# An attention layer and a gated expert layer on eight cores: the front rebuilt (order of loads, place of the biases, spreading of the queries)

## The chip, the cores and the metric

One Trainium2 chip, all 8 of its cores, one program. The time is device microseconds of the slowest core; less is better. Cores 0 to 3 work on one batch, 4 to 7 on the other, and each core has 256 of the 1024 queries and all keys of its batch.

## The reference

```python
x = L0_attn_x                       # (2, 1024, 128)
xn = (x - mean) / sqrt(var + 1e-5)  # over the last axis
# first layer: 16 heads of 8, rotary
q, k, v = xn @ wq.T + bq, xn @ wk.T + bk, xn @ wv.T + bv
q, k = q * cos + rotate_half(q) * sin, k * cos + rotate_half(k) * sin
a1 = softmax(q @ k.T / sqrt(8)) @ v @ wo.T + bo
# second layer: 8 heads of 128, 8 experts a head, the best two of sigmoid(xn @ sel.T) with normed weights
v2 = sum_e gate_v[e] * (xn @ v_w[h, e]);  q2, k2 = xn @ q_w[h].T, xn @ k_w[h].T
ctx = softmax(q2 @ k2.T / sqrt(128)) @ v2
a2 = sum_{h,e} gate_o[h, e] * (ctx @ o_w[h, e])
return x + a1 + a2
```

## The kernel before, in words

Tokens lie on partitions in 8 tiles of 128 (the core's own 256 queries first, tiles 0 and 1). Products that need full precision are either float32 or split into a rounded high part and a low rest (x_hi, x_lo and so on).

**Front.** SP loads the tokens in two halves of four tiles (L299), then the tables, wqk, wo1 and the first raw_v (L300 to L306); ScalarE's queue loads w_in, the rotary table and, after POOL has blanked b_in_s, the biases (L442 to L445). TensorE turns an identity 28 times as a warm-up (L678). For each half VectorE takes mean and variance (L974, L977), adds eps (L980), ScalarE takes the root (L470), VectorE inverts it and makes one Newton step (L983 to L987) and normalises (L989). TensorE turns the four tiles (L685), ScalarE copies them to xt (L474), TensorE projects them onto keys, queries, values and gate logits (L699), each product followed by a bias product, a row of ones on a partition of one_row times b_in_s (L701). A bank of 1024 columns holds keys and queries of two tiles in its lower half and values and logits in its upper half; three such banks are turned round (st_at, DOUBLES), later the same room serves as three banks of 512 (SINGLES). fill(key) waits until the bank's previous content was read, and st_freed counts that. VectorE rotates queries and keys out of PSUM (L1009 to L1032), ScalarE moves the values (L480), rounds queries and keys into qs and ks (L463, L498), and VectorE subtracts for the low parts (L1047, L1039). A slot of 32 columns a head holds a column for the maximum, the high part, the high or low part again, and zeros. TensorE turns all queries at once (L724), ScalarE copies them to q_turned (L516), and four heads of a group are spread into q_t, one head per copy with the other heads' rows times zero, by head_mask: group 0 by VectorE (L1058), groups 1 to 3 by ScalarE (L453). Keys are turned (L712) and copied to k_t (L502).

**Maxima before the beats.** BEFORE lists, for TensorE, ScalarE and VectorE alike, ten key maxima ("X": two products of 512 columns, L780; one VectorE reduction over 1024 columns, L1121) with other items between them: turned keys of groups 1 and 2 ("K"), the forms wq'wk of the second layer ("F", L734, from k_centred that POOL makes at L353), and projected queries ("Q", L742). After each Q ScalarE rounds the tokens (x_hi at L533, xs_hi at L535). The gate logits' exponentials (L526) stand before the list and load another table. Then the maxima are turned (L787) and put into row 0 of each slot of q_t (put_rows, L564).

**Beats.** 32 beats (4 groups of heads by 8 key tiles) follow, each with four score products (L936), exponentials (L614, two halves), and the products with the values one beat later (L921); beside each stands one more key maximum and other work (BESIDE), among it the gates in 13 parts on VectorE. POOL splits x_lo and xs_lo behind x_hi (L365, L366). The second layer's eight steps follow the beats and are not touched by the change.

Every engine takes its instructions in program order, so a wait holds everything queued behind it on that engine.

Of the kernel before, what the change touches and what calls it, by code (L numbers as in the profile page):

```python
# [47 lines left out]
DOUBLES, SINGLES = 3, 3  # L48
# [3 lines left out]
WARM = 28  # L52
# [13 lines left out]
def first_layer_fillers():  # L66
# [5 lines left out]
    between = [("K", 1, 0), ("K", 1, 1), ("F", 0), ("F", 1), ("Q", 0), ("K", 2, 0), ("Q", 1), ("K", 2, 1)]  # L72
# [46 lines left out]
def number_fills():  # L119
# [4 lines left out]
    def count(item):  # L124
        if item[0] in "XBVMNOCD":
            d[item] = len(d)
        if item[0] in "KFQSAT":
            st[item] = len(st)

    for k in range(2):  # L130
        st["x", k] = len(st)
        for t in range(k * NT // 2, (k + 1) * NT // 2, 2):
            st["in", t] = len(st)
    st["queries"] = len(st)
    single = len(st)
    for k in range(2):
        count(("K", 0, k))
# [13 lines left out]
    return d, st, single  # L151


D_AT, ST_AT, ST_SINGLE = number_fills()


def st_room(n):


    return max(n - SINGLES + 1, ST_SINGLE) if n >= ST_SINGLE else n - DOUBLES + 1  # L160
# [9 lines left out]
REST_COLS = 1 + E2 + P  # L170


def build(nc, x, w_in, wo_t, b_in, turns, rest_in, wqk, wv, wo, out):
# [6 lines left out]
    def sem(name):  # L180
# [11 lines left out]
    head_mask = sb(common, "head_mask", [P, GH])  # L192
    rest_s = sb(common, "rest_s", [P, REST_COLS])
    rs_b, rank_s, bo_s = rest_s[:, 0:1], rest_s[:, 1:1 + E2], rest_s[:, 1 + E2:]
# [22 lines left out]
    q_turned = sb(front, "q_turned", [P, NG, QS])  # L217
    w_in_s = sb(front, "w_in_s", [P, W_IN])
    b_in_s, one_row = sb(front, "b_in_s", [P, 3 * P]), sb(front, "one_row", [P, P])
# [3 lines left out]
    rstd, newton = sb(front, "rstd", [P, NT]), sb(front, "newton", [P, NT])  # L223
    front_bytes = 4 * (2 * NT * D + NT * W_IN + NT * P + (NT + NQ) * NH1 * SLOT + NG * QS + W_IN + 4 * P
                       + 2 * NT * HD1 + NT * 10)
# [38 lines left out]
    def st_at(n):  # L264
        if n >= ST_SINGLE:
            at = (n - ST_SINGLE) % SINGLES * HALF
            return psum[:, at:at + HALF]
        return psum[:, n % DOUBLES * WIDE:(n % DOUBLES + 1) * WIDE]
# [6 lines left out]
    ident_made, blanks_made, mask_made = sem("ident_made"), sem("blanks_made"), sem("mask_made")  # L275
    var_made, sqrt_made, xn_made = sem("var_made"), sem("sqrt_made"), sem("xn_made")
# [163 lines left out]
    def _(act):  # L440
# [44 lines left out]
        for t in range(0, NT // 2, 2):  # L485
            move_projected(t)
# [804 lines left out]
```

## Time and profile before

| what | value |
|---|---|
| median of three runs (lowest to highest) | 287.09 us (286.97 to 287.84) |
| profiled execution, its own time | 286.95 us |
| its span on the slowest core (6) | 285.1 us |
| spans of all cores | 281.9 to 285.1 us |
| busy on core 6: PE, DVE, ACT, POOL | 268.2, 214.3, 158.9, 159.7 us |

The time of the profiled execution is the one to set a sum against; its span is the time from the first to the last instruction of core 6. Engines: PE is TensorE's matmul part, PEld its weight loads, DVE is VectorE, ACT ScalarE, POOL GpSimd. A float32 product shows as two records. The rows further down are all of core 6 where no other core is named.

### The profile page before, as it was taken

To read this page: it belongs to the slowest core of one execution; us is meant where nothing else is said; L and a number is where in the kernel's file an instruction comes from. 1 tells how busy PE (TensorE), PEld (TensorE's weight loads), DVE (VectorE), ACT (ScalarE), POOL (GpSimd) and SP (SyncE) were. 2 spreads that over 40 slices of the span, in tenths; PEclk is the share of its full clock that TensorE was granted. 3 is DMA by queue.
4 is the path that set the end of the run, shared out by engine and by line. 5 is a ranking of instruction groups with operands and counts; after the bars stand their busy time and mean duration, and the time that the engine had idled before them with its cause. 6 is when DMAs were issued, how large, how long until landed. Compare 5 with 4: busy or idle time off the path is not lost.

```text
span 285.1 us, 4570 instructions; the slowest of 8 cores (281.9 to 285.1 us)
## 1 busy us (share of the span) xinstructions
PE 268.2 (94%) x1540; PEld 209.2 (73%) x1540; DVE 214.3 (75%) x620; ACT 158.9 (56%) x386; POOL 159.7 (56%) x116
## 2 busy tenths in 40 slices
PE   7699697999999899999999999999999999999982
PEld 7588475555565556787888888888888888888871
DVE  1746786999867344576888888888888888789476
ACT  1127986886876875663563663653753653552700
POOL 5030447030530355179859859859759759639870
PEclk9799997999999999999999999999999999999998
DMA  6600000002000020222012021022022002001000
GB/s 165 195 3 0 0 0 2 1 2 74 2 0 0 2 75 0 76 75 74 3 74 74 2 76 74 0 76 74 0 77 74 0 3 74 0 1 73 3 0 18
DMA packets 3480, 10.84 MB, mean 38 GB/s; under 512 B 385, under 2 KB 898, under 8 KB 3330
## 3 DMA queue, kind: packets, MB, share of 16 engines
q1 hardware_dynamic: 3168, 10.23, 11.0%
q10 hardware_dynamic: 290, 0.33, 0.4%
q8 instruction: 12, 0.20, 0.3%
q14 instruction: 10, 0.08, 0.1%
HBM read 10.43 MB, written 0.13 MB: 37 GB/s over the span
## 4 chain that ended last, share of the span: by engine, by line
PE 77%; ACT 6%; DVE 5%; POOL 4%; issue 4%; DMA 3%; POOLq 0%; DVEq 0%; ACTq 0%
PE psum L765 14%; PE psum L767 14%; PE psum L766 13%; PE psum L936 7%; PE psum L868 7%; PE psum L921 6%; PE psum L780 4%; PE psum L829 2%; PE psum L699 2%; ACT q_t L564 2%; DMA x_all<-in_x 2%; POOL p_sum L418 2%; PE psum L701 2%; DVE acc L1146 1%; DVE max_pad L1121 1%
## 5 line engine op out<-in xcount | busy, mean ns | idle before, releaser
L578 ACT ACTIVATE prod<-psum,gates 128x128 f32<-128x128 f32 x192 | 54.6, 371 | 47.4 <-PE psum L767 47.4
L1146 DVE SCALAR_TENSOR_TENSOR v_f<-psum,gates,v_f 128x128 f32<-128x128 f32 x256 | 69.5, 342 | 6.5 <-PE psum L767 6.5
L765 PE MATMUL psum<-wv_hi,x_hi 128*128 128x512 f32 x128 | 57.0, 445 | 1.1 <-ACT q_t L564 1.1
L767 PE MATMUL psum<-wv_lo,x_hi 128*128 128x512 f32 x128 | 50.5, 395 | 0.0
L766 PE MATMUL psum<-wv_hi,x_lo 128*128 128x512 f32 x128 | 50.4, 393 | 0.0
L1121 DVE TENSOR_REDUCE max_pad<-psum 128x1 f32<-128x1024 f32 x32 | 38.4, 1216 | 9.4 <-PE psum L780 9.2
L614 ACT ACTIVATE prob<-psum 128x512 f32<-128x512 f32 x64 | 34.6, 597 | 15.4 <-PE psum L936 15.1
L371 POOL TENSOR_TENSOR wv_lo<-raw_v,wv_hi 128x1024 fp32r<-128x1024 f32 x8 | 19.2, 2398 | 39.0 <-ACT wv_hi L544 29.7
L1144 DVE TENSOR_SCALAR v_f<-psum,gates 128x128 f32<-128x128 f32 x64 | 19.5, 347 | 26.2 <-PE psum L767 26.1
L1146 DVE SCALAR_TENSOR_TENSOR acc<-psum,go,acc 128x128 f32<-128x128 f32 x128 | 34.6, 343 | 1.4 <-PE psum L767 0.6
L401 POOL TENSOR_TENSOR part<-prod 128x768 f32<-128x768 f32 x16 | 29.4, 1836 | 10.3 <-ACT prod L578 10.3
L868 PE MATMUL psum<-prob,v_f 128*128 128x256 f32 x128 | 32.5, 379 | 0.0
L418 POOL TENSOR_TENSOR p_sum<-prob 128x1024 f32<-128x1024 f32 x8 | 19.5, 2438 | 22.4 <-ACT prob L636 16.8
L765 PEld LDWEIGHTS psum<-wv_hi,x_hi 128*128 128x128 f32 x128 | 24.2, 189 | 7.9 <-DVE go L1185 1.9
L636 ACT ACTIVATE prob<-psum 128x512 f32<-128x512 f32 x32 | 19.2, 608 | 18.5 <-PE psum L767 18.1
L936 PEld LDWEIGHTS psum<-q_t,k_t 128*128 128x128 f32 x128 | 18.2, 195 | 14.4 <-ACT prob L614 5.9
L767 PEld LDWEIGHTS psum<-wv_lo,x_hi 128*128 128x128 f32 x128 | 24.0, 188 | 5.7
L936 PE MATMUL psum<-q_t,k_t 128*128 128x256 f32 x128 | 25.4, 317 | 2.0 <-ACT q_t L564 1.8
L766 PEld LDWEIGHTS psum<-wv_hi,x_lo 128*128 128x128 f32 x128 | 24.2, 189 | 4.0
L868 PEld LDWEIGHTS psum<-prob,v_f 128*128 128x128 f32 x128 | 23.7, 189 | 3.7
L780 PE MATMUL psum<-k_t,q_t 128*128 128x512 f32 x64 | 22.2, 430 | 1.2 <-ACT k_t L502 0.7
L1173 DVE TENSOR_REDUCE m_pad<-psum 128x1 f32<-128x1024 f32 x16 | 19.5, 1220 | 3.8 <-PE psum L829 3.8
(154 smaller groups left out, 482.5 us busy)
## 6 DMA issues: line engine op xcount, KB each, us to landing
raw_v<-in_wv SPq DMA_DIRECT2D x8, 512.0 KB, 3.3
raw_o<-in_wo SPq DMA_DIRECT2D x8, 512.0 KB, 3.3
wqk_s<-in_wqk SPq DMA_DIRECT2D x1, 1024.0 KB, 9.8
x_all<-in_x SPq DMA_DIRECT2D x2, 256.0 KB, 5.7
w_in_s<-in_w_in ACTq DMA_DIRECT2D x1, 256.0 KB
out<-acc SPq DMA_DIRECT2D x1, 128.0 KB, 1.7
rest_s<-in_rest_in SPq DMA_DIRECT2D x1, 68.5 KB, 6.1
turns_s<-in_turns ACTq DMA_DIRECT2D x1, 64.0 KB, 6.4
```

What stands on the lines that cost most here:

```text
L401: ins = pool.tensor_tensor(part2[:, :, :, :], prod[:, ts, 0:2, :], prod[:, ts, 2:4, :], ALU.add)
L418: ins = pool.tensor_tensor(p_sum[:, :], prob[:, slots[0], :], prob[:, slots[1], :], ALU.add)
L578: ins = act.activation(prod[:, t, e, :], bank[:, e * P:(e + 1) * P], ACT.Copy, scale=gates[:, col:col + 1])
L614: act.activation(prob[:, b % PROBS, k * HALF:(k + 1) * HALF], drain(("beat", b, k)), ACT.Exp, scale=SCALE1).then_inc(st_freed, 1)
L765: pe.matmul(bank, l_hi, r_hi, start=True, stop=False)
L766: pe.matmul(bank, l_lo, r_hi, start=False, stop=False)
L767: return pe.matmul(bank, l_hi, r_lo, start=False, stop=True)
L780: ins = pe.matmul(bank[:, cols], q_t[:, g, j, t * P:(t + 1) * P], k_t[:, g, cols], start=True, stop=True)
L868: ins = pe.matmul(pv[:, 0:QS], v_f[s % 2][:, t, :], prob[:, (2 * s + k // 2) % PROBS, at:at + QS], start=t == 0, stop=t == NT - 1)
L936: ins = pe.matmul(bank[:, c * QS:(c + 1) * QS], k_t[:, g, t * P:(t + 1) * P], q_t[:, g, 2 * k + c, :], start=True, stop=True)
L1121: ins = dve.tensor_reduce(max_pad[:, g, t, j, 0:1], d_at(n), AX_X, ALU.max)
L1146: ins = dve.scalar_tensor_tensor(out=outs[side], in0=src, scalar=g, in1=outs[side], op0=ALU.mult, op1=ALU.add)
```

## The change

SP loads tokens, then w_in, and everything else after w_in has landed. TensorE's warm-up has 24 turns instead of 28, followed by three one-row bias products into the banks of keys and queries, which now have banks of their own (keys_at); the products of the tokens are added to them. Values have no bias in the front: bv is added to the turned output of the first layer. Values of tiles 4 to 7 ("I") are projected among the maxima. The root is taken of 4 (var + eps) and the Newton step is written with fewer operations behind the root. POOL fills q_t with zeros, and the queries are turned group by group and copied from PSUM, each head's 32 rows alone, with no mask; group 3 ("G") is done in beat 2. x_hi, xs_hi are rounded in beats 1 and 2; the table load and exponentials of the logits stand after ("K", 2, 0).

```diff
-WARM = 28
+WARM = 24
...
-    between = [("K", 1, 0), ("K", 1, 1), ("F", 0), ("F", 1), ("Q", 0), ("K", 2, 0), ("Q", 1), ("K", 2, 1)]
+    between = [("I", 4), ("I", 6), ("K", 1, 0), ("K", 1, 1), ("F", 0), ("F", 1), ("Q", 0), ("K", 2, 0), ("Q", 1), ("K", 2, 1)]
...
-    for b, item in ((5, ("K", 3, 0)), (8, ("K", 3, 1)), (11, ("Q", 2)), (14, ("Q", 3))):
+    for b, item in ((2, ("G", 3)), (5, ("K", 3, 0)), (8, ("K", 3, 1)), (11, ("Q", 2)), (14, ("Q", 3))):
...
+FRONT = [("I", 0), ("I", 2), ("G", 0), ("K", 0, 0), ("K", 0, 1)]
...
+    keys_at = [psum[:, 3 * HALF:5 * HALF], psum[:, 5 * HALF:6 * HALF]]
+    tokens_at = [psum[:, 6 * HALF:7 * HALF], pv]
...
+        sp.dma_start(w_in_s[:, :], w_in).then_inc(w_loaded, 16)
+
+        sp.wait_ge(w_loaded, 16)
         sp.dma_start(rest_s[:, :], rest_in).then_inc(tables_loaded, 16)
...
+        pool.wait_ge(xn_made, 2)
+        pool.memset(q_t[:, :, :, :].bitcast(F32), 0.0).then_inc(zeros_made, 1)
         pool.memset(max_pad[:, :, :, :, :], 0.0).then_inc(blanks_made, 1)
...
-        pool.wait_ge(q_spread, GH)
+        pool.wait_ge(k_lo_made, 2)
         pool.wait_ge(wqk_loaded, 16)
...
-        act.dma_start(w_in_s[:, :], w_in).then_inc(w_loaded, 16)
+        act.dma_start(b_in_s[0:1, :], b_in.rearrange("(a n) -> a n", a=1)).then_inc(b_loaded, 16)
...
+        def spread(g, bank):
+
+            rows_of = [slice(j * SLOT, (j + 1) * SLOT) for j in range(GH)]
+            for j in range(GH):
+                ins = act.activation(q_t[rows_of[j], g, j, :], bank[rows_of[j], 0:QS], ACT.Copy)
+            return ins
+
+        def spread_wide():
+
+            act.wait_ge(q_turned_wide, 1)
+            for j in range(GH):
+                rows = slice(j * SLOT, (j + 1) * SLOT)
+                ins = act.activation(q_t[rows, 1:3, j, :], pv[rows, :].rearrange("p (g n) -> p g n", g=2), ACT.Copy)
+            ins.then_inc(q_spread_wide, 1)
...
+        for k in range(2):
+            find_roots(k)
+            move_tokens(k)
+        move_projected(0)
+        round_queries()
+        move_projected(2)
...
         round_keys(0)
-        act.activation(q_turned[:, :, :].rearrange("p g n -> p (g n)"), drain("queries"), ACT.Copy).then_inc(st_freed, 1)
+        act.wait_ge(zeros_made, 1)
+        spread(0, drain(("G", 0))).then_inc(st_freed, 1)
         round_keys(1)
         for k in range(2):
             move_keys(0, k)
...
+        spread_wide()
...
-            if item[0] == "Q":
-                round_tokens(item[1])
+            if item == ("K", 2, 0):
+                find_chances()
         put_rows(0)
...
-            if b == 3:
-                round_tokens(2)
+            if 1 <= b <= 3:
+                round_tokens(b - 1)
...
+            row = b_in_s[0:1, KEY:width].rearrange("p (a n) -> p a n", a=1).broadcast_to([1, copies, width])
+            pe.matmul(bank[:, 0:copies * width], one_row[0:1, :], row, start=True, stop=False)
...
         keep_warm(WARM)
...
+        pe.wait_ge(b_loaded, 16)
+        pe.wait_ge(bias_put, 1)
+        put_bias(keys_at[0][:, 0:HALF], NQ, QRY + P)
+        put_bias(keys_at[0][:, HALF:WIDE], NT // 2 - NQ, QRY)
+        put_bias(keys_at[1], NT // 2, QRY)
...
+        turn_tokens(0)
+        keep_warm(4)
+        project_keys(0)
+        turn_tokens(1)
+        project_values(0)
+        project_keys(1)
+        project_values(2)
...
-        keep_warm(12)
-
+        keep_warm(6)
         pe.wait_ge(q_hi_made, 2)
         pe.wait_ge(q_lo_made, 1)
-        bank = fill("queries")
...
+        pe.wait_ge(blanks_made, 1)
+        turn_queries(0, fill(("G", 0))).then_inc(st_filled, 1)
+        pe.wait_ge(x_moved, 2)
+        turn_queries(1, pv)
+        turn_queries(2, pv[:, QS:2 * QS]).then_inc(q_turned_wide, 1)
...
+        turn_keys(0, 0)
+        keep_warm(6, tokens_at[0])
+        turn_keys(0, 1)
...
-            dve.tensor_scalar(var, var, EPS, None, ALU.add).then_inc(var_made, 1)
...
+            then(dve.tensor_scalar(w, var, EPS, 4.0, ALU.add, ALU.mult))
+            then(dve.reciprocal(w, w))
             dve.wait_ge(sqrt_made, k + 1)
...
+            mark(dve.reciprocal(r, s))
+            then(dve.tensor_tensor(z, s, w, ALU.mult))
+            then(dve.tensor_tensor(r, r, z, ALU.add))
...
-            dve.tensor_copy(xo_t[:, :], d_at(n)[:, 0:QS]).then_inc(d_freed, 1)
+            dve.tensor_scalar(xo_t[:, :], d_at(n)[:, 0:QS], bv_s[:, 0:1], None, ALU.add).then_inc(d_freed, 1)
```

## Rows read from the trace of the kernel before

**Rows 1.** The page: chain that ended last, share of the span by engine

```profile
PE 77%; ACT 6%; DVE 5%; POOL 4%; issue 4%; DMA 3%; POOLq 0%; DVEq 0%; ACTq 0%
```

**Rows 2.** Timeline of PE: start us, us, engine, line, tiles [idle before <-releaser]

```profile
1.53 5.95 PE L678 MATMUL psum<-ident 128*128 128x128 f32 x28 [1.53 <-POOL ident L332]
9.85 0.66 PE L685 MATMUL psum<-ident,xn 128*128 128x128 f32 x4 [2.37 <-DVE xn L989]
...
29.30 0.73 PE L780 MATMUL psum<-k_t,q_t 128*128 128x512 f32 x2 [0.69 <-ACT k_t L502]
...
42.33 0.38 PE L787 MATMUL psum<-ident,max_pad 128*128 128x128 f32 x2
44.34 1.02 PE L936 MATMUL psum<-q_t,k_t 128*128 128x256 f32 x4 [1.62 <-ACT q_t L564]
...
59.59 1.04 PE L936 MATMUL psum<-q_t,k_t 128*128 128x256 f32 x4 [0.20 <-ACT q_t L564]
```

**Rows 3.** Timeline of DVE up to the first beat

```profile
5.92 0.87 DVE L974 BATCH_NORM_STATS2 stats<-x_all 128x6 f32<-128x128 f32 x4 [5.92 <-DMA x_all<-in_x]
...
7.24 0.17 DVE L980 TENSOR_SCALAR mv<-mv 128x4 f32<-128x4 f32 x1
...
8.69 1.11 DVE L989 TENSOR_SCALAR xn<-x_all,mv,rstd 128x128 f32<-128x128 f32 x4
...
15.95 0.42 DVE L1009 TENSOR_TENSOR q_turned<-psum,turns_s 128x256 f32<-128x256 f32 x1 [2.17 <-PE psum L701]
...
22.24 0.43 DVE L1047 TENSOR_TENSOR qs<-tok,qs 128x256 fp32r<-128x256 f32 x1 [2.82 <-ACT qs L463]
...
24.83 0.69 DVE L1039 TENSOR_TENSOR ks<-tok,ks 128x512 fp32r<-128x512 f32 x1
...
30.14 4.69 DVE L1121 TENSOR_REDUCE max_pad<-psum 128x1 f32<-128x1024 f32 x4 [1.21 <-PE psum L780]
36.90 7.08 DVE L1121 TENSOR_REDUCE max_pad<-psum 128x1 f32<-128x1024 f32 x6 [2.07 <-PE psum L780]
```

**Rows 4.** Stretches: us, busy PE, PEld, DVE, ACT, POOL, PEclk, DMA share, GB/s

```profile
7.06:10.47 3.41, 1.04 (x10) 0.80 (x9) 2.93 (x17) 0.20 (x1) 0.00 (x0) 1.00 0.93 266
10.47:13.89 3.42, 3.40 (x11) 2.58 (x10) 2.80 (x16) 0.80 (x2) 0.24 (x1) 0.50 0.39 143
13.89:44.60 30.71, 25.43 (x173) 21.94 (x172) 20.04 (x35) 21.55 (x37) 10.74 (x7) 1.00 0.01 1
```

**Rows 5.** Timeline of ACT, 24 to 60 us

```profile
29.15 3.41 ACT L453 ACTIVATE q_t<-q_turned,head_mask 128x768 fp32r<-128x768 f32 x4
...
34.60 1.06 ACT L502 ACTIVATE k_t<-psum 128x512 fp32r<-128x512 f32 x2
...
38.73 1.06 ACT L533 ACTIVATE x_hi<-xt 128x1024 fp32r<-128x1024 f32 x1
...
42.75 1.53 ACT L564 ACTIVATE q_t<-psum 1x256 fp32r<-1x256 f32 x4
...
53.15 2.12 ACT L614 ACTIVATE prob<-psum 128x512 f32<-128x512 f32 x4
```

**Rows 6.** The page: DMA issues, KB each, us from issue to landing

```profile
wqk_s<-in_wqk SPq DMA_DIRECT2D x1, 1024.0 KB, 9.8
```

**Rows 7.** Chain of waits, 0 to 60 us: start us, us, what

```profile
14.32 0.43 PE psum L699 x2
...
23.33 1.31 PE psum L678 x12
```

**Rows 8.** Timeline of POOL up to the first beat

```profile
13.65 2.55 POOL L346 MEMSET v_st<- 128x2944 f32 x1 [8.98 <-DVE xn L989]
...
29.02 1.89 POOL L353 TENSOR_TENSOR k_centred<-wqk_s 128x1024 f32<-128x1024 f32 x1 [12.55 <-DVE q_t L1058]
```

**Rows 9.** Timeline of PE on core 0, first and ninth beat

```profile
41.77 0.74 PE L936 MATMUL psum<-q_t,k_t 128*128 128x256 f32 x4 [1.62 <-ACT q_t L564]
...
56.50 1.04 PE L936 MATMUL psum<-q_t,k_t 128*128 128x256 f32 x4 [0.20 <-ACT q_t L564]
```

More of the change, by code:

```diff
@@ L46 @@
 PAIRS = 2
-DOUBLES, SINGLES = 3, 3
+SINGLES = 3
 BEATS = NG * NT
 LEAD = 2
-WARM = 28
+WARM = 24
 ROWS_BEAT = NT - 2
@@ L126, in count @@
             d[item] = len(d)
-        if item[0] in "KFQSAT":
+        if item[0] in "IGKFQSAT":
             st[item] = len(st)
[L130 to L137, printed above, removed]
+    for item in FRONT:
+        st[item] = len(st)
     for item in BEFORE:
@@ L667, in fill, with keep_warm @@
             n = ST_AT[key]
-            wait(pe, st_freed, st_room(n))
-            if key[0] == "in" and key[1] >= NT // 2:
-                pe.wait_ge(k_read, (key[1] - NT // 2) // 2 + 1)
+            wait(pe, st_freed, n - SINGLES + 1)
             return st_at(n)
-        def keep_warm(count):
+        def keep_warm(count, place=pv):
             for _ in range(count):
-                pe.transpose(pv[:, 0:P], ident[:, :], ident[:, :])
-        keep_warm(WARM)
-        for k in range(2):
+                pe.transpose(place[:, 0:P], ident[:, :], ident[:, :])
@@ new lines, in turn_tokens, with project_keys, project_values @@
+            ins.then_inc(x_turned, 1)
+        def project_keys(k):
+            pe.wait_ge(x_moved, k + 1)
+            pe.wait_ge(w_loaded, 16)
+            for t in range(k * NT // 2, (k + 1) * NT // 2):
+                slot, end = key_slot(t)
+                last = t in (NQ - 1, NT // 2 - 1, NT - 1)
+                ins = pe.matmul(slot, xt[:, t * P:(t + 1) * P], w_in_s[:, KEY:end], start=False, stop=last)
+                if last:
+                    ins.then_inc(keys_projected, 1)
+        def project_values(t):
+            end = W_IN if t < NQ else SEL_O
+            bank = fill(("I", t))
+            for c in range(2):
+                at = c * QS
+                ins = pe.matmul(bank[:, at:at + end - VAL], xt[:, (t + c) * P:(t + c + 1) * P], w_in_s[:, VAL:end],
+                                start=True, stop=True)
+            ins.then_inc(st_filled, 1)
@@ L705, in turn_keys, with turn_queries @@
+        turn_tokens(0)
[5 more added lines that the diff above has]
+        project_values(2)
+        def turn_queries(g, bank):
+            for t in range(NQ):
+                ins = pe.transpose(bank[:, t * P:(t + 1) * P], qs[:, t, g * GH:(g + 1) * GH, :].rearrange("p j r -> p (j r)"),
+                                   ident[:, :])
+            return ins
         def turn_keys(g, k):
@@ L1053, in _ @@
             split_keys(c)
-        dve.wait_ge(mask_made, 1)
-        dve.wait_ge(st_freed, ST_AT["queries"] + 1)
-        for j in range(GH):
-            dve.tensor_scalar(q_t[:, 0, j, :], q_turned[:, 0, :], head_mask[:, j:j + 1], None, ALU.mult).then_inc(q_spread, 1)
         def cube(a):
```

172 lines of the change are left out of this document (74 added, 98 removed).

## The prediction

> **What bounds the kernel now.** I read the chain of waits first: TensorE holds 77% of it [rows 1], so from the first beat to the end the kernel goes at TensorE's pace. A change of the front can only move the time at which the first beat starts. On the slowest core, 6, that is 44.34 us [rows 2], in a span of 285.1; 240.8 us follow. Then I read the front engine by engine. VectorE gets its first tokens at 5.92 [rows 3]; projected keys and queries reach it at 15.95, after 2.17 idle, though the tokens were on their way to TensorE at 9.85 [rows 2, 3]: its bank is filled only when the bias products and the value products of both tiles are through as well, up to 13.89 at half the clock [rows 4]. From 29.30, when the first key maximum is computed, to 42.75 ScalarE is the late one: the three masked spreads of queries 1 to 3 (3.41), x_hi and its fellow, and put_rows at the end [rows 5]; VectorE is idle 2.07 before its second run of maxima [rows 3]. The chain therefore changes hands three times before it settles on TensorE.
>
> **Part by part**, on core 6.
>
> *Loads.* w_in leaves ScalarE's queue and goes behind both token halves on SP's; rest, wqk, wo1 and raw_v are held until it has landed. Now it competes with the tokens, 256 KB each. Without it the first half lands between 3.3 (half of the 5.2 us that it now takes, which two equal loads share) and 5.9 (nothing gained); I take 4.3, near the lower end, as part of the time does not shrink with bytes. It is hardly worth choosing, since below 5.6 it is not what TensorE waits for (next step). Behind the new wait stand wqk and raw_v. With w_in in by 7 and 9.8 us for wqk as now [rows 6] it is there by 17.7; POOL wants it at 19.9 at the earliest. Cost 0; with that cover gone, each us goes to F0 and from there to the maxima queued behind it.
>
> *Normalisation.* Between aggregate and xn stand 1.45 us now (7.24 to 8.69): six small VectorE steps and the root [rows 3]. After it two steps (0.4) hide the root and three (0.55) follow: 0.5 saved per half. Tokens to xn_made: 3.9 now, 3.4 then, so 7.7.
>
> *Bias.* 32 bias records become three one-row products of 512, 256 and 512 columns, ahead of the tokens. A float32 product of 256 columns is two records and 0.43 us at the high clock [rows 7], so 1280 columns cost 2.15, or 4.3 at the low one. No row shows a product over one partition; I bound it by 1.1 (one record instead of two) and 4.3 and take 2.15, as the time follows the columns in the rows here. The 28 warm-up transposes take 0.2125 each, twelve later ones 0.109 [rows 2, 7]: the warm-up runs at 1.2 GHz. 24 end at 6.63, the high clock is granted from 7.06 [rows 4], so the bias ends at 6.63 + 0.43 + (2.15 - 0.21) = 9.0. That is later than xn (7.7): the bias has become the bound, and the token turn moves only from 9.85 to 9.0. Copy to xt and first product follow as now (9.85 to 11.29): 10.4.
>
> *Clock.* In 7.06 to 10.47 TensorE was busy 1.04 us and the next 3.42 us were granted 0.50 [rows 4]. With the bias there, that stretch is filled, and the drop at 10.47 goes. The Trainium skill, "TensorE: Matmul & The Clock Gate", Part 4 (PE-mode transpose), says that a transpose does not count as work for the clock. By that rule warm-up and fillers would not raise it, the bias would cost 4.3, and the time would be near 284 (a rival below). The trace disagrees: only transposes ran before the grant of 1.00 at 7.06 [rows 2, 4].
>
> *Projection.* Keys and queries of tiles 0 and 1 take 0.86 (11.3), tiles 2 and 3 0.43. The second root stands behind the copy of the first tokens on ScalarE (10.3), so xn of the second half is ready at 10.5 + 0.55 + 1.1 = 12.2, and VectorE starts to rotate then instead of at 15.95. Its run over queries and four key tiles is 3.47 (15.95 to 22.24 - 2.82): 15.7. q_hi no longer comes late (the 2.82 go), as one value copy stands ahead of it instead of three. The next 2.59 (22.24 to 24.83) are as now: 18.3, against 24.83 [rows 3]. The first split ends at 19.0. ScalarE has rounded the first keys at 17.0, spreads group 0 (four copies of 32 rows; nearest row put_rows, 1.53 for four [rows 5]; four 512-column copies at 0.53 bound it above with 2.1) to 18.55, then rounds the rest: second split 19.25 to 19.95. POOL's zeroing of q_t waits for 12.2 and takes 4096 columns at v_st's 2.55 / 2944 [rows 8], 3.6: 15.8, hidden by 1.2. If a column cost twice that, group 0 would wait until 19.4, 2.4 later, and all behind it; at half of it nothing changes. Turning keys, six fillers and copying end at 21.35; the first maximum starts on TensorE at 21.45 against 29.30, on VectorE at 22.3.
>
> *Maxima.* ScalarE's 3.41 of masked spreads become four copies of 32 x 512: 2.1 by the 0.53 of a full 512-column copy [rows 5], between 1.5 (put_rows) and 3.4 (as now). To 23.5. POOL's k_centred now waits for the key split (19.95), not the spread [rows 8]. Ten maxima at 1.17 (4.69 for four [rows 3]) end at 34.2. TensorE, in order, gets to Q0 after the seventh maximum (29.9), and behind that ScalarE has Q0 1.0, one key copy 0.5, table load and logits 2.0 (32.57 to 34.60, behind the spreads [rows 5]), Q1 1.0, a key copy 0.5 and put_rows 1.5: 6.6, so the first beat starts at about 36.6. VectorE is 2.4 ahead: ScalarE stays the late one, and only after it would the maxima be next. TensorE is idle some 2 us before the first keys are turned, so a clock drop near 20 is possible. It would cost between 0 and 1.7 (half of the 3.42 that a drop lasted [rows 4]); I take 0.4, near the low end, since ScalarE and VectorE pace that stage: 37.0. Gain 7.3.
>
> *Given back in the beats.* x_hi, xs_hi (1.06 each [rows 5]) and the spread of group 3 (1.53) now stand behind the exponentials of beats 1 and 2. Core 0, without a clock drop, goes from first to ninth beat in 14.73, core 6, with one, in 15.25 [rows 2, 9]: 1.84 a beat. ScalarE then needs, to the end of beat 4: 0.6 + 5 x 1.06 (2.12 for two [rows 5]) + 3.65 + the two copies that stand in beat 3 as now (1024 and 512 columns, by the same rows 1.06 and 0.53) = 11.1. With its staging ring of three TensorE waits for the first half of the last pair, so beat 5's second scores start at 10.6, not at 9.2 + 0.4. Bounds of the loss: 0 (VectorE's maxima and gate steps are as late anyway) and 3.65 (all that was moved). I take 1.0, which the working gives.
>
> *Edits at nothing.* Value bias as the scalar of a copy that is made anyway; value products 4 and 6 among the maxima (0.66 each, under VectorE's 1.17, the seven late steps counted above); masks and b_in's blanking gone, off the path; POOL's later blanks, done at 19.9.
>
> **Sum.** Span 37.0 + 240.8 + 1.0 = 278.8. The profiled execution is 1.85 above its span, and 0.14 below the median of the three runs: 280.6.
>
> **Rivals.**
> - *ScalarE pays all.* The 3.65 us moved stay whole, and q-copies of 32 rows cost a little more. For it: ScalarE is late at put_rows both now and then. Against: VectorE, not TensorE, may be what those beats wait for. 280.6 + 2.65 = 283.2, little less than the upper bounds of the spreads would add.
> - *The clock.* The bias at the low clock costs 2.15 more, a further drop before the maxima about 1.3: 284.0. For it: idle 16.9 to 19.1 and 33.3 to 36.6; after the wait of 1.62 the first scores take 1.02 on core 6 and 0.74 on core 0 [rows 2, 9], so a drop follows such a wait. Against: that drop cost only 15.25 - 14.73 = 0.5.
> - *Slower than before: the low clock through the front.* Place: TensorE from 6.6 to 37. Each drop of 3.4 us takes up to 1.7 if every product in it is on the path; four (6.8 against the 6.5 gained) are the point from which it decides, and five give 289.1. For it: the new front leans on fillers of transposes to bridge its waits. Against: from 13.89 to the first beat TensorE is granted 1.00 with 25.43 of 30.71 us busy [rows 4], waits and fillers included.
> - *The change does not do what it says:* the front's loads and bias win nothing since xn was not the bound; that is half true in my own sum. If the landing did count and the bias fitted before it, the token turn would be at 7.8 and the time 279.0, the good end.
>
> **Chances.** Forecast 0.58 (own range 279.3 to 282.2), good end 0.08, ScalarE 0.15, clock 0.12, slower 0.04, and 0.03 that several small losses eat all. A measurement of this kernel tells 0.3% (0.9 us) from no change. So faster 0.93, same 0.03, slower 0.04. The range 278.4 to 283.7 holds the forecast, most of the good end and of the ScalarE case, about 0.8; what it leaves out is mainly the clock case.
>
> **What would show it.** Right: bias products end near 9.0 and token turn right behind; queries' rotation starts near 12.2; first maximum on TensorE at 21 to 22; first beat at 36 to 38; ninth beat 16 after the first; ScalarE without gaps in beats 1 to 4. Wrong: bias at 11 (clock), a gap before F0 whose releaser is a DMA or POOL, first beat after 39, or a first beat at 37 and a ninth later than 54.

## The result, and the profile after

The changed kernel takes 283.79 us (median of five runs), against 287.09 before. The ratio to the kernel before is 0.9868, with a 95% interval of 0.9838 to 0.9898; all ratios below are to that kernel too. A run can fall in a slow state, in which the cores of one die show a lower clock: one of the five (312.5 us) did and counts in no ratio, and on the chip of two runs further down all did, so that from these the beats alone are read, which end before that clock sets in.

The forecast was 280.6, so the gain came, at 3.3 us instead of 6.5, and the median lies 0.09 above the upper end of the range (283.7). The profiled execution took 283.61, its span is 281.8 on core 5, and the cores lie between 280.3 and 281.8. The rows below are of core 5.

From the page: TensorE's share of the chain, and two loads.

```profile
PE 80%; ACT 8%; POOL 4%; issue 4%; DMA 1%; DVE 1%; POOLq 0%; DVEq 0%; ACTq 0%
...
wqk_s<-in_wqk SPq DMA_DIRECT2D x1, 1024.0 KB, 7.8
x_all<-in_x SPq DMA_DIRECT2D x2, 256.0 KB, 4.0
```

TensorE holds 80% of the chain, 77% before [rows 1]. wqk lands 7.8 us after its issue, 9.8 before [rows 6]; nothing waited for it.

TensorE's timeline, to set against [rows 2]:

```profile
1.53 5.38 PE L688 MATMUL psum<-ident 128*128 128x128 f32 x24 [1.53 <-POOL ident L330]
6.84 2.62 PE L693 MATMUL psum<-b_in_s,one_row 1*128 1x512 f32 x6
9.40 0.66 PE L713 MATMUL psum<-ident,xn 128*128 128x128 f32 x4
...
10.74 2.93 PE L722 MATMUL psum<-w_in_s,xt 128*128 128x256 f32 x8 [0.25 <-ACT xt L483]
...
22.87 0.70 PE L824 MATMUL psum<-k_t,q_t 128*128 128x512 f32 x2 [0.73 <-ACT k_t L510]
...
34.51 0.38 PE L831 MATMUL psum<-ident,max_pad 128*128 128x128 f32 x2
38.18 1.22 PE L983 MATMUL psum<-q_t,k_t 128*128 128x256 f32 x4 [3.29 <-ACT q_t L573]
```

The bias products end at 9.46 and the token turn starts right behind, 0.4 later than forecast. The next line is the surprise. 768 columns of float32 products take 2.93 us, where [rows 7] make it 1.3. Then the first key maximum starts at 22.87 (forecast 21.45, before 29.30), the first beat at 38.18 (forecast 37.0, before 44.34), and TensorE has waited 3.29 for it, against 1.62 before.

The reason stands in the stretches (columns as in [rows 4]):

```profile
7.30:10.72 3.42, 3.19 (x14) 1.64 (x13) 1.38 (x10) 0.63 (x2) 0.00 (x0) 1.00 0.50 114
10.72:14.13 3.41, 3.39 (x12) 3.03 (x13) 2.68 (x12) 0.15 (x1) 1.53 (x1) 0.50 0.94 241
...
38.02:41.44 3.42, 3.26 (x12) 2.87 (x12) 1.14 (x2) 1.91 (x5) 0.00 (x0) 0.50 0.00 0
```

From 7.30 to 10.72 TensorE was busy for 3.19 of 3.42 us, and the clock granted next was 0.50, which is 1.2 GHz. Before the change the same happened after a stretch with 1.04 us busy [rows 4]. So how long TensorE was busy does not tell by itself whether the clock is kept. The last line is a second drop, at the first beat.

VectorE, to set against [rows 3]:

```profile
3.81 0.87 DVE L1021 BATCH_NORM_STATS2 stats<-x_all 128x6 f32<-128x128 f32 x4 [3.81 <-DMA x_all<-in_x]
...
6.06 1.11 DVE L1036 TENSOR_SCALAR xn<-x_all,mv,rstd 128x128 f32<-128x128 f32 x4
...
10.97 0.18 DVE L1032 RECIPROCAL rstd<-root 128x4 f32<-128x4 f32 x1 [2.19 <-ACT root L477]
...
12.92 0.42 DVE L1053 TENSOR_TENSOR q_turned<-psum,turns_s 128x256 f32<-128x256 f32 x1 [0.38 <-PE psum L722]
...
18.82 0.69 DVE L1088 TENSOR_TENSOR ks<-tok,ks 128x512 fp32r<-128x512 f32 x1
20.72 0.69 DVE L1088 TENSOR_TENSOR ks<-tok,ks 128x512 fp32r<-128x512 f32 x1 [1.21 <-ACT ks L506]
23.68 11.85 DVE L1164 TENSOR_REDUCE max_pad<-psum 128x1 f32<-128x1024 f32 x10 [2.26 <-PE psum L824]
40.30 1.23 DVE L1164 TENSOR_REDUCE max_pad<-psum 128x1 f32<-128x1024 f32 x1 [4.77 <-PE psum L824]
...
44.83 1.06 DVE L1121 TENSOR_TENSOR oh<-rest,top 128x640 f32<-128x640 f32 x1
...
46.95 1.86 DVE L1123 TENSOR_TENSOR oh<-oh,rest_s 128x640 f32<-128x640 f32 x1
```

Tokens land at 3.81, xn of the first half is made at 7.17 and TensorE comes for it only at 9.40. The second half waits 2.19 for its root, which stands behind the first copy on ScalarE, as forecast. The rotation starts at 12.92 (12.2 forecast), and the second key split waits again. VectorE is then idle 4.77 before its eleventh maximum. The last two lines are gate steps over 640 elements, which take 0.81 where POOL is idle (the run with POOL's splits taken away, below).

ScalarE, to set against [rows 5], and POOL:

```profile
22.67 2.38 ACT L459 ACTIVATE q_t<-psum 32x512 fp32r<-32x512 f32 x4
...
33.16 1.28 ACT L534 ACT_TABLE_LOAD   x1
...
36.62 1.51 ACT L573 ACTIVATE q_t<-psum 1x256 fp32r<-1x256 f32 x4
...
43.80 1.52 ACT L451 ACTIVATE q_t<-psum 32x256 fp32r<-32x256 f32 x4
45.34 1.06 ACT L544 ACTIVATE xs_hi<-xt 128x1024 fp32r<-128x1024 f32 x1
...
48.86 2.00 ACT L627 ACTIVATE prob<-psum 128x512 f32<-128x512 f32 x4
```

```profile
12.60 3.52 POOL L341 MEMSET q_t<- 128x4096 f32 x1 [9.64 <-DVE xn L1036]
...
42.83 2.38 POOL L363 TENSOR_TENSOR x_lo<-xt,x_hi 128x1024 fp32r<-128x1024 f32 x1 [15.20 <-ACT x_hi L542]
45.17 2.96 POOL L364 TENSOR_TENSOR xs_lo<-xt,x_hi 128x1024 fp32r<-128x1024 f32 x1
```

The wide spread took 2.38 for four copies (2.1 forecast), the narrow ones 1.5. POOL's zeroing of q_t took 3.52, as worked out, and held nobody. In beats 2 and 3 ScalarE runs from the spread of group 3 into xs_hi; at the same time POOL splits x_lo and xs_lo, and there VectorE's two steps are slow, 1.86 for the longer. The ninth beat starts 17.1 after the first (16 forecast).

A table over all cores shows what one core cannot. It was made from the traces with the granted clock's own records; "first grant" is when the clock first reaches 2.4 GHz, a drop is a later stretch at 1.2; the fall in the last microseconds of a core is left out.

```
                 first grant  drops (start, length)       first beat  to last beat  from there to the end
before, core 0       6.4      none                           41.77       68.41        172.0
before, core 6       7.1      10.5 3.4; 44.6 3.4             44.34       68.84        172.0
before, the others   4.6-7.3  2, 4 two, 1, 5, 7 one, 3 none  41.5-43.5   68.4-68.9    171.9-172.1
after, 7 cores       6.4-7.6  9.8-11.0 3.4; 37.1-38.3 3.4    37.6-38.4   70.7-70.8    172.0-172.9
after, core 2        4.9      8.3 3.4; 35.6 6.8              36.67       72.41        172.5
```

Before, two cores had no drop and three had two. After, all eight have both: one behind the bias products, one at the first beat.

### The profile page after: what moved, and what is told of

It reads as the page before. It is cut to its first block, busy times and chain, and to the rows that moved or that the text cites. A ratio compares the mean times of both kernels' runs of the same rounds, so it can differ in the third digit from the quotient of the medians.

```text
span 281.8 us, 4473 instructions; the slowest of 8 cores (280.3 to 281.8 us)
## 1 busy us (share of the span) xinstructions
PE 264.4 (94%) x1492; PEld 204.0 (72%) x1492; DVE 213.6 (76%) x613; ACT 160.2 (57%) x394; POOL 162.9 (58%) x116
## 4 chain that ended last, share of the span: by engine, by line
PE 80%; ACT 8%; POOL 4%; issue 4%; DMA 1%; DVE 1%; POOLq 0%; DVEq 0%; ACTq 0%
PE psum L809 14%; PE psum L811 14%; PE psum L810 14%; PE psum L912 7%; PE psum L983 7%; PE psum L968 6%; PE psum L824 5%; PE psum L873 2%; PE psum L688 2%; ACT q_t L573 2%; POOL p_sum L416 2%; DMA raw_o<-in_wo 1%; DVE acc L1189 1%; PE psum L722 1%; ACT prob L627 1%
## 5 line engine op out<-in xcount | busy, mean ns | idle before, releaser
L1189 DVE SCALAR_TENSOR_TENSOR v_f<-psum,gates,v_f 128x128 f32<-128x128 f32 x256 | 69.6, 343 | 6.5 <-PE psum L811 6.5
L1164 DVE TENSOR_REDUCE max_pad<-psum 128x1 f32<-128x1024 f32 x32 | 38.4, 1217 | 11.5 <-PE psum L824 11.2
L399 POOL TENSOR_TENSOR part<-prod 128x768 f32<-128x768 f32 x16 | 29.5, 1841 | 10.9 <-ACT prod L587 10.9
L983 PE MATMUL psum<-q_t,k_t 128*128 128x256 f32 x128 | 26.1, 320 | 4.7 <-ACT q_t L573 3.5
```

The lines of the kernel that those rows point to most:

```text
L399: ins = pool.tensor_tensor(part2[:, :, :, :], prod[:, ts, 0:2, :], prod[:, ts, 2:4, :], ALU.add)
L983: ins = pe.matmul(bank[:, c * QS:(c + 1) * QS], k_t[:, g, t * P:(t + 1) * P], q_t[:, g, 2 * k + c, :], start=True, stop=True)
L1164: ins = dve.tensor_reduce(max_pad[:, g, t, j, 0:1], d_at(n), AX_X, ALU.max)
L1189: ins = dve.scalar_tensor_tensor(out=outs[side], in0=src, scalar=g, in1=outs[side], op0=ALU.mult, op1=ALU.add)
```

## The experiments

All times "to last beat" are from the first score product of beat 0 to that of beat 31, and can be read to 0.1 us on eight cores, which is finer than the time of a run. Cores are compared at about the same first grant, because where the drops fall hangs on it. Of the times, only those of the run "all that helped, first form" and of the last two runs lie clear of the changed kernel's; the others that have an interval overlap with its 0.9838 to 0.9898, so that there the starts of the beats carry the argument and not the time.

**The bias products over 128 rows.**

```diff
+        pool.memset(b_in_s[:, :], 0.0).then_inc(bias_blank, 1)
+        link(pool.memset(one_row[:, :], 0.0))
         pool.memset(one_row[0:1, :], 1.0).then_inc(bias_put, 1)
...
+        act.dma_start(turns_s[:, :, :, :], turns.rearrange("p (a t e) -> p a t e", a=2, e=HD1)).then_inc(turns_loaded, 16)
+        act.wait_ge(bias_blank, 1)
         act.dma_start(b_in_s[0:1, :], b_in.rearrange("(a n) -> a n", a=1)).then_inc(b_loaded, 16)
-        act.dma_start(turns_s[:, :, :, :], turns.rearrange("p (a t e) -> p a t e", a=2, e=HD1)).then_inc(turns_loaded, 16)
...
-            row = b_in_s[0:1, KEY:width].rearrange("p (a n) -> p a n", a=1).broadcast_to([1, copies, width])
-            pe.matmul(bank[:, 0:copies * width], one_row[0:1, :], row, start=True, stop=False)
+            row = b_in_s[:, KEY:width].rearrange("p (a n) -> p a n", a=1).broadcast_to([P, copies, width])
+            pe.matmul(bank[:, 0:copies * width], one_row[:, :], row, start=True, stop=False)
```

> The change, with the three bias products over 128 rows (127 of them zero) instead of one row; the same columns. Theory: products over one row do not hold the clock, and the drop that follows them on all eight cores (10.72 to 14.13 on core 5) costs the front 1.3 us. Then with 128 rows no core, or at most one or two, has a drop between 8 and 15 us, the eight products of the first half's keys take 1.3 us instead of 2.9, the first beat comes 1.0 to 1.5 us earlier (36.7 to 37.2 instead of 38.2), the time goes to about 282.5. Rival (what counts is only how busy TensorE is, or the drop is tied to the warm-up): the drop stays where it is, first beat 38.2, time 283.8.

Measured: no core has a drop between 8 and 15 us. TensorE on core 0:

```profile
6.71 2.77 PE L697 MATMUL psum<-b_in_s,one_row 128*128 128x512 f32 x6
...
10.60 1.57 PE L726 MATMUL psum<-w_in_s,xt 128*128 128x256 f32 x8 [0.25 <-ACT xt L487]
```

The biases are also loaded later, behind POOL's blanking and the rotary table, but the products start when they did (6.71, and 6.84 with the change). They cost about the same (2.77 on this core, 2.62 there), and the keys' products behind them take 1.57 instead of 2.93. Cores 0 and 2, first grant 7.5 and 7.3, start the first beat at 36.91 and 36.81, 1.4 earlier than at the same first grant after the change (38.28 at 7.4, 38.18 at 7.3). So the theory holds for the first drop. The time did not follow (282.5 was expected): 284.84 us, ratio 0.9898 (0.986 to 0.9936). On the other six cores, with first grants from 4.4 to 6.1, a new drop came at 18.0 to 19.8, on five of them 6.8 us long, in the wait before the keys are turned; those five start the first beat at 38.0 to 38.8. What the front gained at the first drop was lost there in the next wait.

**The bias first, the warm-up behind it.**

```diff
-        keep_warm(WARM)
+        keep_warm(6)
...
+        keep_warm(18)
```

> The change, with the one-row bias products after 6 of the 24 warm-up turns instead of after all; 18 turns follow them. TensorE is busy as long as before without a gap. Theory (products over one row do not count for the clock): the first grant of 1.00 comes later than the 4.4 to 7.6 us of all runs so far, at 8 to 11 on most cores, the bias costs the full 4.3 us of the low clock, the token turn starts at about 10.9 instead of 9.4. Rival (any busy TensorE counts): first grant at 4.4 to 7.6 as ever, token turn at 9.5 at the latest.

TensorE on core 2:

```profile
1.53 1.54 PE L688 MATMUL psum<-ident 128*128 128x128 f32 x6 [1.53 <-POOL ident L330]
3.00 4.63 PE L693 MATMUL psum<-b_in_s,one_row 1*128 1x512 f32 x6
7.57 4.10 PE L688 MATMUL psum<-ident 128*128 128x128 f32 x18
11.46 0.83 PE L714 MATMUL psum<-ident,xn 128*128 128x128 f32 x4
```

The engine runs without a gap from 1.53 to 11.5, yet the first grant comes at 11.4 to 12.5 us on all eight cores, where it is 4.2 to 7.6 in every other run. The bias costs 4.63, the full low clock, and the turns behind it run slow as well. By the theory the grant was to come at 8 to 11 and the bias to cost 4.3: the direction is right, the grant comes later still, and so does the token turn (11.46 for 10.9). The one execution took 288.22. This is the cleanest of the runs on the clock: the same work in another order.

**w_in beside the tokens again.**

```diff
+        act.dma_start(w_in_s[:, :], w_in).then_inc(w_loaded, 16)
         act.dma_start(b_in_s[0:1, :], b_in.rearrange("(a n) -> a n", a=1)).then_inc(b_loaded, 16)
...
-        sp.dma_start(w_in_s[:, :], w_in).then_inc(w_loaded, 16)
-
-        sp.wait_ge(w_loaded, 16)
```

> The change, with w_in back on ScalarE's queue ahead of the others and nothing held until it has landed. Theory (the bias products, which end at 9.46, bound the token turn, and xn is ready at 7.2): the first tokens land 1 to 2 us later than 3.8, at 4.4 to 5.9, xn is ready at 7.8 to 9.3, and nothing behind moves: the first beat within 0.2 of 38.2, the time the same within 0.3. Rival (the order of loads carries the gain): first beat and time later by 1 to 2 us.

Tokens landed at 4.3 to 6.5. Where they landed before 5.6, nothing changed: 38.24 and 38.01 for the first beat at first grants of 7.4 and 7.1, against 38.28 and 38.03. On core 4 they landed at 6.50, later than the bias products hide, and the first beat came 0.7 later than at the same first grant. Core 7, tokens at 4.96 and first grant 4.3, got one more drop, before the maxima, and a longer first one, and ended 284.0. The time is 285.22, ratio 0.9908 (0.9872 to 0.9943), which the interval can't tell from the change's. So the order of loads gives nothing to a core whose tokens land before 5.6. In these two profiles it narrows the spread of the landings (3.5 to 4.1 with the change) and so spares the time, which is that of the slowest core, a late one; with the same order on SP other runs show landings up to 4.7, and beyond 5 where ScalarE's two loads are swapped as in the 128-row run.

**Turns of the identity before the first beat.**

```diff
         turn_rows(0)
+        keep_warm(28)
```

> The change, with 28 turns of the identity (3.05 us at the high clock) on TensorE between the turned maxima and the first beat, where it now waits 3.3 us. Theory: the drop at 38.0 that all cores show comes from that wait; it goes, and since the drop cost 0.4 from first to last beat before the change (68.8 with it, 68.4 without), first to last beat goes from 70.8 to 70.3 or 70.4, the time down by 0.4. The first beat itself stays at 38.2 within 0.2. Rival (the drop is what the beats lose): first to last beat goes to 68.5, time down by 2.3.

No core has a drop at the first beat, and from first to last beat all take 69.5 to 69.6 instead of 70.7 to 70.8. That is 1.2 us, three times what the drop had cost before the change and half of what the rival said. The time was 282.96 (0.9839, 0.9788 to 0.9891). The 1.1 above the 68.4 of before stay, without any drop on either side; what they are made of is asked from here on.

**Logits earlier.**

```diff
-            if item == ("K", 2, 0):
+            if item == ("K", 1, 1):
                 find_chances()
```

> The change, with ScalarE's table load and the two exponentials of the gate logits (2.0 us) moved from behind the key copy that follows the first projected queries to behind the second turned key copy, where ScalarE has gaps of 1.0, 0.8 and 0.7 us. Theory: ScalarE's run before the first beat (6.6 us from the first projected queries on) is what sets the first beat; it comes 1.2 to 1.5 us earlier, at about 36.8, with VectorE's tenth maximum (35.5) and TensorE's turn (34.5) next; time down by 1.2 to 1.5. Rival (VectorE's maxima set it): no more than 0.3.

At first grants of 7.0 and 7.1 the first beat starts at 36.80 and 36.87, against 38.11 and 38.03 (1.2 to 1.3 earlier): ScalarE's run sets it. The time was only 283.15 (0.984, 0.9782 to 0.9899), since the drop, which had fallen before or at the first beat, now falls into the beats whole: they take 71.6 to 71.9. Two cores have it elsewhere, at 19, and 69.55 in the beats.

**Tokens rounded before the beats again.**

```diff
             if item == ("K", 2, 0):
                 find_chances()
+            if item[0] == "Q":
+                round_tokens(item[1])
...
-            if 1 <= b <= 3:
-                round_tokens(b - 1)
+            if b == 3:
+                round_tokens(2)
```

> The change, with x_hi and xs_hi rounded behind the projected queries again, ahead of the beats, as before the change (the spread of group 3 stays in beat 2). Theory (ScalarE sets the first beat, and in the beats its moved work costs about a third of itself): first beat 1.9 to 2.1 us later than with the change at the same phase of the clock (40.1 for 38.1), first to last beat 0.6 to 1.0 shorter, time up by 1.0 to 1.4, 284.9. Rival (moving it gained nothing, what is saved ahead is paid behind): the two cancel within 0.3.

The first beat comes at 38.4 to 39.4, 1.8 to 1.9 later than at the same first grant, and first to last beat takes 69.9 to 70.3. Whether the two cancel hangs on the first grant: at 4.9 the last beat starts 0.6 earlier than with the change (108.48 against 109.08), at 6.3 it starts 1.4 later (109.65 against 108.22 at 6.4). The time was 284.67 (0.9899, 0.9883 to 0.9916). How much of this is the drop, 6.8 us long here on all cores and partly spent in the wait, can't be told from this run, so it decides neither for the theory nor for the rival.

**ScalarE's work in the beats spread over.**

```diff
-    for b, item in ((2, ("G", 3)), (5, ("K", 3, 0)), (8, ("K", 3, 1)), (11, ("Q", 2)), (14, ("Q", 3))):
+    for b, item in ((7, ("G", 3)), (5, ("K", 3, 0)), (8, ("K", 3, 1)), (11, ("Q", 2)), (14, ("Q", 3))):
...
-            if 1 <= b <= 3:
-                round_tokens(b - 1)
+            if b in (1, 4, 10):
+                round_tokens((1, 4, 10).index(b))
```

> The change, with group 3 spread in beat 7 instead of 2, xs_hi rounded in beat 4 instead of 2 and its row of ones in beat 10 instead of 3. Theory: the 1.1 us by which first to last beat is longer than before with no drop on either side (69.55 against 68.43) is ScalarE's load in beats 1 to 3; spread over more beats it goes to 0.2 to 0.4, so with the drop at the first beat 70.0 instead of 70.8, the ninth beat at 16.2 instead of 17.1; time down by 0.8. Rival (VectorE or POOL set the pace there): first to last beat stays at 70.6 or more.

It failed. With the drop at the first beat, five cores take 71.1 from first to last beat, 0.3 more than the change. The time was 284.91 (0.9911, 0.9892 to 0.9931). Two of TensorE's waits on the slowest core, 7, whose drops lie elsewhere, and two of VectorE's gate steps:

```profile
53.54 0.44 PE L831 MATMUL psum<-ident,max_pad 128*128 128x128 f32 x2 [0.50 <-DVE max_pad L1164]
...
55.61 0.44 PE L747 MATMUL psum<-ident,qs 128*128 128x128 f32 x2 [0.68 <-ACT q_t L573]
...
44.66 2.50 DVE L1121 TENSOR_TENSOR oh<-rest,top 128x640 f32<-128x640 f32 x1
...
48.22 2.28 DVE L1123 TENSOR_TENSOR oh<-oh,rest_s 128x640 f32<-128x640 f32 x1
```

The turned maxima of group 1 wait for VectorE, and group 3, now behind them, waits for put_rows on ScalarE: this second wait, 0.68 where the beat after put_rows waited 0.20 with the change, is made by the new place of group 3 itself. The gate steps show what held VectorE. They take 2.50 and 2.28 instead of 0.81 while POOL makes xs_lo (44.08 to 46.48) and q_lo (47.45 to 49.81).

**All that helped, first form.** The edits of the 128-row bias, the earlier logits and the spread-over work, 16 turns before the first beat, and 12 more turns of the identity before the first turned keys.

```diff
-            if item == ("K", 2, 0):
+            if item == ("K", 1, 1):
...
-    for b, item in ((2, ("G", 3)), (5, ("K", 3, 0)), (8, ("K", 3, 1)), (11, ("Q", 2)), (14, ("Q", 3))):
+    for b, item in ((7, ("G", 3)), (5, ("K", 3, 0)), (8, ("K", 3, 1)), (11, ("Q", 2)), (14, ("Q", 3))):
...
+        keep_warm(12, tokens_at[0])
...
+        keep_warm(16)
```

> All that helped together: bias products over 128 rows, 12 more turns of the identity before the first turned keys, logits behind the second key copy, 16 turns before the first beat, ScalarE's work in the beats spread over. Theory (each part pays for its own cause): no drop on any core between 8 us and the end of the beats, first beat at 35.5 to 35.9, first to last beat 68.6 to 69.0, spans of 276.6 to 277.6, time 279.0 to 279.8. Rival (VectorE is the next bound ahead of the beats, and the waits only move): first beat at 36.5, time above 281.

281.36 us, ratio 0.9784 (0.9749 to 0.9818). No core has a drop, and the first beat is at 34.8 to 35.7, a little better than expected. But first to last beat takes 70.1, more than 69.55, and the time is 1.5 above what was expected: neither theory nor rival had the beats right. On core 5 TensorE waits for no exponentials between first and ninth beat any more, but 0.8 for VectorE's maxima, whose gate steps are slowed beside POOL's splits here too (1.89 for the longer), and 0.7 for put_rows ahead of group 3, as in the last run.

**POOL's splits away from the gate steps, ScalarE's load kept.**

```diff
         for c in range(2):
             split_keys(c)
+        dve.wait_ge(x_moved, 2)
+        dve.tensor_copy(x_hi[:, :], xt[:, :]).then_inc(x_hi_made, 1)
...
-                act.activation(x_hi[:, :], xt[:, :], ACT.Copy).then_inc(x_hi_made, 1)
+                act.activation(xs_hi[:, :], xt[:, :], ACT.Copy).then_inc(spare, 1)
+                act.wait_ge(spare, 1)
...
+        keep_warm(28)
```

> The change with 28 turns before the first beat (as in the run with the filled wait, whose cores have 69.55 from first to last beat and no drop), and x_hi made by VectorE behind the second key split instead of by ScalarE in beat 1; ScalarE makes a copy of the same size into xs_hi in beat 1 all the same, so that its load is as it was. POOL then splits x_lo and xs_lo ahead of the beats, beside maxima that VectorE reads from PSUM. Theory (the 1.1 us that first to last beat is longer than before come from POOL's splits beside VectorE's gate steps, one of which takes 1.86 instead of 0.81): first to last beat 68.5 to 68.8, the gate step 0.81. Rival (ScalarE's added load costs them): 69.3 or more, with the gate step at 0.81 all the same.

VectorE's gate step and POOL's split on core 5:

```profile
45.81 0.81 DVE L1127 TENSOR_TENSOR oh<-oh,rest_s 128x640 f32<-128x640 f32 x1
```

```profile
27.58 2.36 POOL L363 TENSOR_TENSOR x_lo<-xt,x_hi 128x1024 fp32r<-128x1024 f32 x1
```

The gate step is back at 0.81, and first to last beat still takes 69.4. The theory falls as it stood: taking POOL's splits away alone gives 0.1. The rival stands for this run: ScalarE's load alone is enough.

**Both away.** The 128-row bias, the earlier logits and both fillings as in the first form; x_hi by VectorE behind the key split, xs_hi by VectorE behind the tenth maximum, nothing but the row of ones (beat 3) and group 3 (beat 2) left to ScalarE.

```diff
-            if 1 <= b <= 3:
-                round_tokens(b - 1)
+            if b == 3:
+                round_tokens(2)
...
+        dve.wait_ge(x_moved, 2)
+        dve.tensor_copy(x_hi[:, :], xt[:, :]).then_inc(x_hi_made, 1)
...
+        dve.tensor_copy(xs_hi[:, :], xt[:, :]).then_inc(xs_hi_made, 1)
```

> All together in another form: bias products over 128 rows, 12 more turns before the turned keys, logits behind the second key copy, 16 turns before the first beat, x_hi and xs_hi made by VectorE (behind the key split, and behind the tenth maximum), group 3 in beat 2, ones in beat 3. Theory: first beat at 35.0 to 35.9 (as in the first combination, 34.8 to 35.7; x_hi delays the first maximum by 0 to 0.5), first to last beat 68.4 to 68.7, no drops, spans of 275.7 to 277.5, time 279 to 280, against 281.4 of the first combination. Rival (ScalarE's load in beat 2 costs as much as POOL's splits did): first to last beat 69.3 or more.

> The second combination once more, unchanged, since its last measurement fell on a chip with a disturbed die. Its undisturbed die had the first beat at 34.6 to 35.7, 68.0 from first to last beat and spans of 274.7 to 276.2. By these the time is 276.2 + 1.8 = 278.0 where no core is disturbed, 0.967 of the kernel before; rival (the disturbed die hid something that the slowest core pays): above 280.

In the first of these two, first to last beat took 68.0 on all eight cores. In the second, the same kernel again, it took 68.0 again, with the first beat at 34.9 to 35.7 and no drop: 278.66 us, ratio 0.9677 (0.9652 to 0.9703), 1.9% faster than the changed kernel by its ratio to the same kernel before (0.9868). Two of its cores:

```profile
core 0: 274.9 us, clock 0.995
...
core 5: 277.1 us, clock 0.995
```

Core 5 is the slowest, and its last part, 174.2 us against 172.0 on core 0, is what it pays; the expected 276.2 of span was missed there by 0.9.

**POOL's splits alone.** As the last, with x_hi made behind the tenth maximum as well, so that POOL splits in the first beats.

```diff
-        dve.tensor_copy(x_hi[:, :], xt[:, :]).then_inc(x_hi_made, 1)
...
         for item in BEFORE:
             if item[0] == "X":
                 key_maxima(*item[1:])
+        dve.wait_ge(x_moved, 2)
+        dve.tensor_copy(x_hi[:, :], xt[:, :]).then_inc(x_hi_made, 1)
```

> The second combination with one thing changed: VectorE makes x_hi behind the tenth maximum instead of behind the key split, so that POOL's splits of x_lo and xs_lo fall beside the gate steps of the first beats again, while ScalarE's load stays as light as in the second combination. So far three of the four cases are seen: both loads 69.55 from first to last beat, ScalarE's load alone 69.44, neither 68.0. Theory (either of the two is enough to bind the first beats, so each hides the other): this case, POOL's splits alone, gives 69.0 to 69.6 with a gate step of 1.5 us or more. Rival (only ScalarE's load binds): 68.0 to 68.3 with the slow gate step all the same.

First to last beat takes 69.4 on all eight cores. VectorE on core 0, the first gate step, 0.48 in the changed kernel:

```profile
37.59 2.47 DVE L1140 TENSOR_SCALAR rest<-rest 128x640 f32<-128x640 f32 x1
```

POOL beside it:

```profile
37.31 2.39 POOL L367 TENSOR_TENSOR xs_lo<-xt,x_hi 128x1024 fp32r<-128x1024 f32 x1
```

The time was 281.17 (0.976, 0.9728 to 0.9791). With it the square is closed:

```
first to last beat, no drop     POOL splits ahead   POOL splits in the beats
x_hi, xs_hi by ScalarE              69.4                 69.55
x_hi, xs_hi by VectorE              68.0                 69.4
```

The lower row also has the 128-row bias, the earlier logits and the fillings ahead of the keys, which the upper one lacks. All of these lie ahead of the beats, and the two cores of the run with the earlier logits that had no drop near the beats took 69.55 all the same. What TensorE waits for confirms the square. Its waits between first and ninth beat, for the filled wait (core 2), POOL's splits ahead (core 5), POOL's splits alone (core 0, two lines) and neither (core 0):

```profile
PE psum L984 <- ACT prob L627: 1.3, 2, 0.9
...
PE psum L985 <- ACT prob L628: 1.5, 2, 1.0
...
PE psum L829 <- DVE max_pad L1170: 0.7, 1, 0.7
PE psum L836 <- DVE max_pad L1170: 0.3, 1, 0.3
...
PE psum L989 <- ACT prob L631: 0.3, 1, 0.3
```

The first number is the time in all. With ScalarE's load TensorE waits for exponentials, with POOL's splits alone for VectorE's maxima, and with neither hardly at all; all eight cores of each run agree within 0.1. Each of the two causes is enough to cost 1.4 us, and both together cost hardly more (1.55).

## What the prediction had right, and the step that failed

The steps, in its order, on the slowest core:

- *Loads, normalisation, bias.* Right in kind: tokens to xn took 3.36, and the bias is what the token turn waits for. The bias took 2.62, where 2.37 was worked out with its part at the low clock, and started 0.2 later. The loads were called worth nothing; that holds for a core whose tokens land before 5.6 and not for one where they land later (core 4 of the run with w_in beside the tokens).
- *Clock.* This is the step that failed. It said that with the bias there the stretch from 7 is filled and the drop at 10.5 goes. It stayed, and on all eight cores instead of three. The failing part is the assumption that a filled stretch keeps the clock, whatever fills it: products over one row do not. The price is 1.4 (the 128-row run). The first beat is late by 1.2 only because the 0.4 set aside for a drop near 20 was not needed: no core has one there, and against 36.6 the beat is 1.6 late.
- *The clock rival.* Its 284.0 lies nearest to the time measured, but that is luck. Its bias at the low clock (4.3, ending at 11) did not come, as the bias took 2.62 and ended at 9.46, and the drop that it expected before the maxima, for the idle time there, came behind the bias products instead. The rule behind it, that turns of the identity would not count, fell as well: in the run with the bias first, six of them and one-row products gave no grant, and the 18 turns behind the products, by themselves, did. What the Trainium skill states ("TensorE: Matmul & The Clock Gate", Part 4), that transposes do not count as a busy TensorE for the clock, does not hold in these runs, where every turn is a pe.transpose.
- *Projection, maxima.* Right apart from the drop: ScalarE's 6.6 us from the first projected queries to put_rows were 6.6 (31.56 to 38.13), and the logits' move showed that they set the first beat.
- *Given back in the beats.* 1.0 was the term, 1.1 was measured without a drop (69.55 against 68.43), and TensorE waits for ScalarE's exponentials there, as worked out. But that is half of the mechanism: POOL's splits beside the gate steps were not in the sum, would cost 1.4 by themselves, and are hidden behind ScalarE's load. That the size came out is in part luck.
- *The drop at the first beat.* Taken over from before at its price of 0.4; it cost 1.2, and TensorE's wait before it grew from 1.62 to 3.29. That the price grew because TensorE has no slack there any more is a guess and was not tested.
- *After the last beat.* 240.8 was carried over whole. Core 5 needs 0.9 more there than core 3. Their chains of waits part at the load of the last wo, core 3 first:

```profile
256.92 3.19 DMA raw_o<-in_wo
```

```profile
256.96 4.15 DMA raw_o<-in_wo
```

All cores now issue that load within a microsecond of each other by their own clocks, where before they were 3.2 apart, so contention is a possible cause; it was not tested, and the cause stays open. Against it: on core 5 all eight loads of wo are slow (3.9 to 4.2), and in the 128-row run, where the cores are 2.0 apart, it takes 4.16 again. The runs after the change have such a core in nearly every profile, and the kernel before has none (3.1 to 3.5 on all cores).

Together: 1.2 + 0.8 + 0.1 + 0.9 = 3.0, the difference between the forecast span of 278.8 and 281.8.

Three sums of the prediction are off by a little and change nothing: w_in by 7 and 9.8 for wqk make 16.8, not 17.7; 1.85 and 0.14 on top of 278.8 make a median of 280.8, not 280.6; and a token turn 1.2 earlier gives 279.4, not 279.0.

## What to carry to other kernels

A product's price has two parts, its columns and what it does to the clock behind it: before work is made thinner, ask what then keeps the clock. Where a front is mended, look at every wait behind it again, since a shorter wait can move a drop of the clock into dearer work, and read first grant and drops on all cores before a first-beat time is compared. Two causes that each bind hide each other: neither is seen by removing one, and only the square of four runs shows both.

## What the runs showed of the hardware

- Products over one row do not hold or raise TensorE's clock; the same columns over 128 rows, of which 127 are zeros, hold it. Busy 3.19 of 3.42 us by one-row products and a few turns: next 1.2 GHz, eight cores of eight. The same with 128 rows: no core of eight. Ten microseconds of unbroken work with one-row products early in it: first grant at 11.4 to 12.5 instead of 4.2 to 7.6. Between one and 128 rows nothing was tried.
- Turns of the identity alone do raise and hold it: only turns ran ahead of the grant at 7.06 [rows 2, 4], and 28 of them in the wait before the first beat kept 2.4 GHz on all eight cores.
- POOL's operations with two inputs in SBUF and VectorE's steps with two inputs in SBUF, and also its scalar step and its rounding copy there, slow each other: 0.81 to 1.86 and to 2.50, 0.48 to 2.47, 0.69 to 2.44 (xs_hi beside q_lo on core 0 of the second run with both away, where it was hidden), and POOL's 2.38 to 2.96. VectorE's maxima out of PSUM stayed at 1.22 beside the same split, and so did its reductions from SBUF, at 0.81. The Trainium skill ("SBUF — State Buffer", "Who interferes with whom") describes an exclusive lock on a shared port pair, where the later one waits for the whole instruction of the other. The traces agree: with two inputs, VectorE's slowed steps end 0.7 after POOL's operation (47.16 and 46.48, 50.50 and 49.81 in the run with the work spread over), wherever in it they began.
- A copy on ScalarE is no cheaper over fewer rows: four of 256 columns take 1.51 over one row and over 32, four of 512 columns 2.38 over 32 rows, and two over 128 rows 1.06 [rows 5].
